# Attention outputs kept transposed, one reciprocal array a batch spread by the loads, head roots on ScalarE, two banks per running maximum

## The chip, the cores and the metric

One core of one Trainium2 chip. The metric is the device time of one launch in microseconds (us), the median of several runs. TensorE, VectorE, ScalarE and GpSimd are called PE, DVE, ACT and POOL in the rows, SyncE is SP; PEld is PE's weight load. SP issues nearly all transfers.

## What is computed

A layer on x of 8 batches x 512 rows x 256 columns, all float32: cross attention over a context of 1601 keys with 16 heads of 16 columns, then a block with causal self attention and four gated experts.

```python
x = x + xattn(layernorm(x), ctx, mask)          # softmax(q k^T / 4) v, heads of 16, @ W_o.T + b_o
# second block, on layernorm(x):
h = rms(x, n1_w)
q, k, v = rms(heads(h @ wq.T), qn_w), rms(heads(h @ wk.T), kn_w), heads(h @ wv.T)
ao = softmax(causal(q k^T / 4)) v @ wo.T        # first 64 columns set to 0
x = x + ao
xf = rms(x, n2_w)
moe = sum over 4 experts of weight * expert(xf) # top 2 of 4, first 64 columns set to 0
return x + moe
```

## The kernel before, in words

The program runs five phases one after the other, each with one hand-written instruction stream per engine. Between phases every engine waits for the others. Streams are tied by semaphores; PSUM is used as rings of banks of 512 float32 columns (class `Ring`, L96 on: a "full" semaphore counted up by the writer, a "free" one by the reader; `acquire` waits for a free bank, `take` for a full one).

**`prepare_phase`** (up to 335 us of the trace) projects queries, keys and values of the cross attention and stores them in scratch memory. The change does not touch it.

**`cross_phase`** (335 to 1556 us). Heads are worked on in groups of four; 8 batches x 4 groups = 32 groups. A group has 13 steps, one for every 128 keys. In a step PE makes four score tiles (`score`, L855, ring of three banks), ACT takes the exponential of each (L1018), and PE multiplies the probabilities of the step before by the values (`products`, L892), which also carry a column of ones, so that row 16 of each head's 32 partitions of the bank `pv` is the denominator. Beside each score PE makes one tile of scores for the maxima of the next group (`chunk`, L840, ring of four banks) on the other half of its rows. DVE reduces each such bank to a maximum per row with one instruction (`unit_max`, L1042; the 66 last columns of four tiles together in L1038). After 52 of them it negates the maxima (`negate`, L1048 to L1051), PE transposes them (`shift_rows`, L866), ACT puts them in place (L991). When a group is over, ACT copies `pv` to SBUF (`outputs`, L998); at the fourth step of the next group PE transposes this back to rows (`natural`, L880, one bank of the maxima ring), and DVE takes reciprocals of the denominators (L1057) and multiplies (L1058). SP stores the result, 128 KB a group. The order of every queue is written out: PE has a score, then a chunk, eight times a step with the products after the second score; the two halves of a unit of maxima are on both sides of the products.

**`self_inputs_phase`** (1556 to 1930 us). One batch after another, with the stages of three batches interleaved by hand on each engine. Per batch: SP loads x and the attention rows (`load_attention`, five transfers); PE transposes the attention rows (`attention_transposed`, L1282) and ACT copies them (L1358); PE projects with W_o (L1289), DVE adds x and bias and computes the two normalisations (L1412 to L1449), each with a root on POOL (L1246, an op to the power -0.5 on 4 columns); PE projects to q, k and v. ACT copies the four tiles of q and k from PSUM (L1358); DVE squares them (L1473), sums them by head (L1476) and POOL raises 128x64 numbers to the power -0.5, once for the keys and once for the queries (`head_root`, L1246). DVE multiplies q and k by these roots (L1483) and by the weight rows (L1488). Then the float32 rows are split into three bfloat16 parts: ACT casts (L242, L246), DVE subtracts for the keys and POOL for the queries (L255). PE transposes the parts (L1109), ACT (six of eight) and DVE (two of eight) copy them out (L1364, L1464).

**`self_phase`** (1930 to 2381 us). As in the cross attention, with 4 steps a group: maxima by DVE (L1766, two instructions a tile, ring of three banks), negation in three parts (L1773 to L1779), PE transposes (L1648), ACT and DVE put them in place (L1732, L1785), scores (L1710, L1713), exponentials (L1749), products (L1679). DVE copies `pv` (L1821); PE transposes it (L1657) after the third maximum of the next group, and DVE has the reciprocal and the product (L1790, L1791) between the third and the fourth maximum.

**`expert_phase`** (2381 us to the end). PE has the experts' products as three float32 passes (L1969 to L1971) and the down projections (L1980). For the next batch it transposes the attention rows (L1930), DVE copies them (L2083), PE projects (L1943), DVE adds (L2090) and normalises. A batch takes 85.6 us.

## Time and profile before

| | us |
|---|---|
| median of 3 runs | 3098.1 (3083.25, 3098.1, 3098.46) |
| the profiled execution, its own time | 3087.73 |
| its span, first to last instruction | 3086.1 |
| busy in the span: PE / DVE / ACT / POOL | 2688.6 / 2038.5 / 1757.6 / 320.0 |
| mean granted PE clock | 0.94 |

In the rows further down a time is us from the start of the span. A line of the timeline gives start, duration, engine, source line, instruction, output, inputs, the shapes, how many instructions are merged, and in brackets how long the engine stood idle before and what ended that.

### The profile page before, as it was taken

Reading aid. Unit: us, or ns where it says so; the run is one execution under the profiler, and the core shown is the slowest. Engines: PE = TensorE matmul, PEld = TensorE weight load, DVE = VectorE, ACT = ScalarE, POOL = GpSimd, SP = SyncE. Lnnn points to the kernel's source line nnn. Section 1 sums busy time; section 2 is a strip of 40 time slices with the busy share of each in tenths; the row PEclk is TensorE's granted clock in tenths of the full one; section 3 lists DMA queues with packets and bytes.
Section 4 is the critical chain, followed back from the end, with each engine's and each line's share of the span. In section 5 each row is a group of like instructions: output and inputs, shape, how many; then the busy total and the mean of one; then the engine's idle time right before and its main releaser. Section 6 shows DMA issues by size and latency. Waiting matters only on the chain. (4 is left out here: it accounts for less than half of the span.)

```text
span 3086.1 us, 50035 instructions
## 1 busy us (share of the span) xinstructions
PE 2688.6 (87%) x16582; PEld 1572.1 (51%) x16582; DVE 2038.5 (66%) x4877; ACT 1757.6 (57%) x3180; POOL 320.0 (10%) x144
## 2 busy tenths in 40 slices
PE   5888799999999999999956774688887899999999
PEld 4666433333333333333335553344444788888887
DVE  3455788999888889999337774778776433333332
ACT  3554178888778888888817766556554222222222
POOL 2111100000000000000027675200000000000000
PEclk9999599999999999999968887799999899999999
DMA  5878913333333333332035433333333000000000
GB/s 211 321 286 310 257 40 68 70 76 64 61 62 62 62 62 71 69 75 47 4 121 170 134 130 123 93 80 85 79 81 97 21 28 28 27 28 27 27 4 11
DMA packets 113718, 283.30 MB, mean 92 GB/s; under 512 B 43843, under 2 KB 70515, under 8 KB 109555
## 3 DMA queue, kind: packets, MB, share of 16 engines
q1 hardware_dynamic: 108531, 266.23, 31.9%
q0 software_dynamic: 5008, 14.96, 1.5%
q8 instruction: 78, 1.28, 0.2%
q14 instruction: 101, 0.83, 0.1%
HBM read 165.30 MB, written 113.34 MB: 90 GB/s over the span
## 5 line engine op out<-in xcount | busy, mean ns | idle before, releaser
L1042 DVE TENSOR_REDUCE cross_mx<-psum 128x1 f32<-128x512 f32 x1536 | 960.4, 684 | 93.8 <-PE psum L840 78.6
L1018 ACT ACTIVATE cross_probs<-psum 128x512 f32<-128x512 f32 (+1 forms) x1664 | 860.8, 604 | 208.0 <-PE psum L855 206.3
L855 PE MATMUL psum<-cross_q_stack,cross_k_stack 50*128 50x512 f32 (+1 forms) x1248 | 493.7, 458 | 42.7 <-ACT cross_probs L1018 38.1
L840 PE MATMUL psum<-cross_k_stack,cross_q_stack 50*128 50x512 f32 (+1 forms) x1536 | 503.9, 418 | 0.4 <-DVE cross_mx L1042 0.4
L855 PEld LDWEIGHTS psum<-cross_q_stack,cross_k_stack 50*128 50x128 f32 (+1 forms) x1248 | 205.4, 181 | 460.9 <-ACT cross_probs L1018 392.9
L2045 ACT ACTIVATE expert_h<-psum 128x512 f32<-128x512 f32 x192 | 114.9, 599 | 444.5 <-PE psum L1971 444.4
L892 PE MATMUL psum<-cross_probs,cross_v_aug 128*17 128x512 f32 (+1 forms) x2496 | 331.0, 602 | 0.4 <-ACT cross_probs L1018 0.4
L1766 DVE CUSTOM_DVE_ANT_0 self_junk<-psum,causal_q 128x128 bf16<-128x128 f32 (+3 forms) x534 | 244.9, 487 | 67.4 <-PE psum L1637 29.1
L1749 ACT ACTIVATE self_probs<-psum 128x256 f32<-128x256 f32 (+3 forms) x512 | 196.4, 440 | 124.6 <-PE psum L1713 122.3
L840 PEld LDWEIGHTS psum<-cross_k_stack,cross_q_stack 50*128 50x128 f32 x1536 | 238.1, 188 | 9.7 <-DVE cross_mx L1042 7.0
L1637 PE MATMUL psum<-self_k_stack,self_q_stack 96*128 96x128 bf16 (+3 forms) x534 | 167.0, 321 | 35.8 <-DMA self_vs<-scratch_vs 19.0
L840 PE MATMUL psum<-kept_k,kept_q 50*128 50x512 f32 (+1 forms) x512 | 175.7, 446 | 12.4 <-DVEq L1030 12.1
L1980 PE MATMUL psum<-kept_down_w,expert_h 128*128 128x192 f32 x1024 | 180.2, 335 | 6.3 <-DVE expert_acc L2155 6.0
L855 PE MATMUL psum<-kept_q,kept_k 50*128 50x512 f32 (+1 forms) x416 | 168.0, 464 | 12.5 <-ACT cross_probs L1018 11.0
L1980 PEld LDWEIGHTS psum<-kept_down_w,expert_h 128*128 128x128 f32 x1024 | 173.4, 196 | 10.2 <-DVE expert_acc L2155 8.6
L1246 POOL TENSOR_TENSOR inputs_head_rs<-inputs_head_ms,half 128x64 f32<-128x64 f32 x16 | 168.7, 10545 | 22.5 <-DVE inputs_head_ms L1477 22.5
L1710 PE MATMUL psum<-self_q_stack,self_k_stack 99*128 99x256 bf16 (+3 forms) x512 | 157.9, 314 | 7.4 <-issue 1.9
L855 PEld LDWEIGHTS psum<-kept_q,kept_k 50*128 50x128 f32 (+1 forms) x416 | 70.7, 184 | 151.2 <-ACT cross_probs L1018 126.6
L2155 DVE SCALAR_TENSOR_TENSOR expert_acc<-psum,expert_lg,expert_acc 128x192 f32<-128x192 f32 x128 | 51.9, 416 | 129.8 <-PE psum L1980 129.8
L1969 PE MATMUL psum<-expert_h_hi,kept_w_hi 128*128 128x512 f32 x320 | 128.8, 402 | 7.5 <-DVE expert_h_lo L2166 7.5
L1241 POOL MEMSET inputs_vs<- 128x1088 f32 x1 | 1.0, 1005 | 1217.1 <-POOLq L708 1217.1
L1970 PE MATMUL psum<-expert_h_lo,kept_w_hi 128*128 128x512 f32 x320 | 127.2, 398 | 0.0
(203 smaller groups left out, 4286.8 us busy)
## 6 DMA issues: line engine op xcount, KB each, us to landing
cross_k_stack<-scratch_k SPq DMA_DIRECT2D x144, 200.2 KB, 7.3
scratch_k<-prep_k_part SPq DMA_DIRECT2D x32, 801.0 KB, 9.3
scratch_q<-prep_q_stack SPq DMA_DIRECT2D x8, 2048.0 KB, 13.3
prep_mask_b<-mask POOLq DMA_DIRECT2D x9, 1601.0 KB, 7.2
scratch_v<-prep_v_aug SPq DMA_DIRECT2D x8, 1768.0 KB, 7.2
self_k_stack<-scratch_ks SPq DMA_DIRECT2D x36, 384.0 KB, 4.2
self_q_stack<-scratch_qs SPq DMA_DIRECT2D x36, 384.0 KB, 4.8
prep_ctx_sb<-ctx_t SPq DMA_DIRECT2D x8, 1601.0 KB, 16.3
```

Source lines behind the costliest of these rows:

```text
L840: last = mm(out, q_stack[g][half(e), r, t * P:(t + 1) * P], k_stack[g][half(e), r, lo:lo + w], start=not masked, stop=True, skip_group_che ...
L855: mm(bank[0:r, :], k_stack[g][half(hh), hh // 2, j * P:j * P + r], q_stack[g][half(hh), hh // 2, :], start=not masked, stop=True, skip_gro ...
L892: last = mm(pv[32 * hh:32 * hh + VW, :], v_aug[g][0:r, j, hh, :], probs[0:r, (g * NKT + j) % SLOTS, hh, :], start=j == 0, stop=j == NKT - 1)
L1018: act.activation(probs[0:r, step % SLOTS, hh, :], bank[0:r, :], ACT.Exp).then_inc(s_sems[1], 1)
L1042: dve.tensor_reduce(mx[:, tt * HG + 2 * pair + e, c:c + 1], bank[:, 0:WIDE], AX.X, ALU.max)\
L1246: pool.tensor_tensor(rs, ms, exponents, ALU.pow).then_inc(sem_out, 1)
L1637: mm(bank[:, 0:w], q_stack[0:PARTS, h, tt * P:(tt + 1) * P], k_stack[0:PARTS, h, 0:w], start=True, stop=True).then_inc(m_sems[0], 1)
L1710: mm(bank[:, 0:S - lo], k_stack[0:ROWS, h, lo:lo + P], q_stack[0:ROWS, h, lo:S], start=True, stop=False)
L1749: act.activation(probs[:, j % 2, hh, 0:S - P * j], bank[:, 0:S - P * j], ACT.Exp)\
L1766: dve.tensor_tensor_reduce(junk[:, (mr.n + mr.before) % 2, 0:w], bank[:, 0:w], causal_q[:, S - w:S], 1.0, -FLT_MAX, ALU.add, ALU.max, mx[: ...
L1969: mm(bank[:, :], high, hi[:, kt, :], start=kt == 0, stop=False)
L1980: last = mm(bank[:, 0:w], src[:, kt, tt * P:(tt + 1) * P], down_w[:, at + kt * w:at + (kt + 1) * w], start=kt == 0, stop=kt == kts - 1)
```

## The change

Five edits. (1) Both attention phases store `pv` as it is, transposed (256 KB a group in place of 128 KB), and the `natural` steps are gone: no transposes by PE, no reciprocal and product per group by DVE. SP gathers the 16 x 512 denominators of a batch into a 128x64 tile (`load_denominators`), DVE takes one reciprocal of it, SP stores it (`store_reciprocals`). The phase that projects the outputs loads them in transposed form with the denominators' reciprocals repeated over 16 partitions by the load (`load_outputs`, four transfers), and DVE multiplies the two (`outputs`, 128x1024); the transposes and copies of the attention rows in the next phases are gone. (2) In the cross phase one DVE instruction reduces the two banks of a unit, and frees both; the chunks are reordered so that the two halves of a unit follow each other around the products. (3) In `self_inputs_phase` ACT squares q and k out of PSUM behind each copy, and takes the square root of the sums by head between its two sets of stack copies; DVE makes a reciprocal and one correction step of it; POOL's two power instructions on heads are gone. (4) The keys' weight row is multiplied into the queries' weight row once, at setup, so that DVE does not multiply the keys by it. (5) Where a ring lost one use, a `skip` keeps its count a multiple of the banks.

```diff
@@ class Ring
+    def skip(self):
+        self.n += 1
@@ setup_phase, vector
-            dve.tensor_scalar(qn, qn, DK ** -0.5, None, ALU.mult).then_inc(dve_setup, 1)
+            dve.scalar_tensor_tensor(qn, qn, DK ** -0.5, kn, ALU.mult, ALU.mult).then_inc(dve_setup, 1)
@@ cross_phase, sync
+                    sp.wait_ge(pv_copied, b * NG + (g + 1))
...
+                        sp.dma_start(scr["o"][ended // NG, ended % NG], o_t[:, g % 2]).then_inc(o_stored[g % 2], 16)
+                    if b > 0 and g == 0:
+                        sp.wait_ge(o_stored[0], 16 * (1 + b * NG // 2 + 1))
+                        sp.wait_ge(o_stored[1], 16 * (1 + b * NG // 2))
...
+                        load_denominators(sp, scr["o"][b - 1], den, den_dma)
+                    if b > 0 and g == 2:
+                        sp.wait_ge(rden_ready, b)
+                        store_reciprocals(sp, scr["rden"][b - 1], den, rden_stored)
@@ cross_phase, tensor: natural() and its calls removed; order of a step
-                        score(sr, g, HG - 1, j, masked)
-                        scored[j] = sr.n
-                        at, units = opened
-                        if units is not None:
-                            chunk(mr, at, units, 0, masked)
...
+                        score(sr, g, HG - 1, j, masked)
+                        beside(mr, HG - 1, units, at, masked)
+                        scored[j] = sr.n
...
+                        score(sr, after[0], 0, after[1], masked)
+                        beside(mr, 0, units, at, masked)
                         if j > 0:
                             products(b, g, sr, j - 1, scored[j - 1])
+                        for hh in (1, 2):
+                            score(sr, after[0], hh, after[1], masked)
+                            beside(mr, hh, units, at + 1, masked)
@@ cross_phase, scalar
-                act.wait_ge(m_sems[0], b * M_U + (M_FIRST + (g - 1) * G_M + 2 * NATURAL_AT + 1))
+                act.wait_ge(o_stored[g % 2], b * (16 * NG // 2) + 16 * (g // 2 + 1))
                 act.wait_ge(pv_done, b * PV_STEPS + (g * NKT + SLOTS))
-                act.activation(o_t[:], pv, ACT.Copy).then_inc(pv_copied, 1)
+                act.activation(o_t[:, g % 2], pv, ACT.Copy).then_inc(pv_copied, 1)
@@ cross_phase, vector
+                turn = (mr.before + mr.n) // 2 % 2
+                mr.take()
+                mr.take()
+                two = psum[:, turn * 1024:(turn + 1) * 1024].rearrange("p (e n) -> p e n", e=2)
...
+                    at_mx = tt * HG + 2 * pair
+                    dve.tensor_reduce(mx[:, at_mx:at_mx + 2, c], two[:, :, 0:WIDE], AX.X, ALU.max)\
+                        .then_inc(m_sems[1], 2)
...
+                        if b > 0 and g == 1 and j == 1:
+                            dve.wait_ge(den_dma, 16 * b)
+                            dve.reciprocal(den, den).then_inc(rden_ready, 1)
@@ new functions
+def load_outputs(sp, outputs, rden, o_raw, spread, sem):
+    for kt in range(KT):
+        groups = outputs[2 * kt:2 * kt + 2].rearrange("g (h r) n -> (g h) r n", r=2 * DK)
+        sp.dma_start(o_raw[:, kt, :], groups[:, 0:DK, :]).then_inc(sem, 16)
+        one_over = rden[kt * H // 2:(kt + 1) * H // 2].unsqueeze(1).to_broadcast([H // 2, DK, S])
+        sp.dma_start(spread[:, kt, :], one_over).then_inc(sem, 16)
+def load_denominators(sp, outputs, den, sem):
+    rows = outputs.rearrange("g (h r) (s n) -> (g h) r s n", r=2 * DK, n=P // 2)
+    sp.dma_start(den, rows[:, DK, :, :]).then_inc(sem, 16)
+def store_reciprocals(sp, rden, den, sem):
+    sp.dma_start(rden.rearrange("h (s n) -> (h s) n", n=P // 2), den).then_inc(sem, 16)
@@ self_inputs_phase, tensor: attention_transposed() removed
+            def project_out(mr, b):
+                pe.wait_ge(o_ready, b + 1)
+                project(mr, m_sems[0], o_raw, wo, D)
@@ self_inputs_phase, scalar
+            def queries_and_keys(sr, slot):
+                for tt in range(TT):
+                    bank = sr.take()
+                    act.activation(qk_slots[:, slot, tt, :], bank, ACT.Copy).then_inc(qk_copied, 1)
+                    act.activation(squares[:, tt, :], bank, ACT.Square).then_inc(s_sems[1], 1)
+            def head_root(b):
+                act.wait_ge(head_in, b + 1)
+                act.activation(head_rs[:], head_ms[:], ACT.Sqrt).then_inc(head_out, 1)
...
                 act.wait_ge(k_stored, 16 * b + 16)
                 stacks(sr, k_stack)
+                if left > 0:
+                    head_root(b + 1)
                 act.wait_ge(q_stored, 16 * b + 16)
                 stacks(sr, q_stack)
@@ self_inputs_phase, vector
+            dve.wait_ge(den_dma, 16 * B)
+            dve.reciprocal(den, den).then_inc(rden_ready, 1)
+            def outputs(b):
+                dve.wait_ge(in_dma, INPUTS * b + INPUTS)
+                dve.tensor_tensor(o_raw, o_raw, spread, ALU.mult).then_inc(o_ready, 1)
...
-                for tt in range(TT):
-                    v.step(dve.tensor_tensor(squares[:, tt, :], qk[:, tt, :], qk[:, tt, :], ALU.mult))
-                v.settle()
...
+            def head_roots(v, b):
+                dve.wait_ge(head_out, b + 1)
+                v(dve.reciprocal(head_rs[:], head_rs[:]))
+                v(dve.scalar_tensor_tensor(head_t[:], head_rs[:], -0.5, head_rs[:], ALU.mult, ALU.mult))
+                v(dve.tensor_tensor(head_t[:], head_t[:], head_ms[:], ALU.mult))
+                v(dve.scalar_tensor_tensor(head_rs[:], head_t[:], 1.5, head_rs[:], ALU.add, ALU.mult))
...
+                if left > 1:
+                    outputs(b + 2)
                 if left > 0:
                     rows_xn(v, b + 1)
                     rows_nat(v, b + 1)
-                dve.wait_ge(k_out, b + 1)
+                dve.wait_ge(qk_copied, b * TT + TT)
+                head_roots(v, b)
                 head_norm(v, u, 1, keys_ready)
@@ self_phase, vector: natural() and its calls removed
+                        if j == 2 and g == 1:
+                            dve.wait_ge(den_dma, 16 * b + 16)
+                            dve.reciprocal(den, den).then_inc(rden_ready, 1)
+                    dve.wait_ge(o_stored[g % 2], b * (16 * NG // 2) + 16 * (g // 2 + 1))
                     dve.wait_ge(pv_done, b * PV_STEPS + ((g + 1) * TT + 2))
-                    dve.tensor_copy(o_t[:], pv).then_inc(pv_copied, 1)
+                    dve.tensor_copy(o_t[:, g % 2], pv).then_inc(pv_copied, 1)
@@ expert_phase: attention_transposed() removed on PE and DVE
+            dve.wait_ge(den_dma, 16 * (B + 1))
+            dve.reciprocal(den, den).then_inc(rden_ready, 1)
...
                 if more:
-                    attention_transposed(mr)
+                    outputs(b + 1)
```

## Rows read from the trace of the kernel before

**Rows 1.** Windows by phase: us, then busy us of PE, PEld, DVE, ACT, POOL; PE clock
```profile
335.00:1556.00 1221.00, 1153.20 (x7428) 439.45 (x7428) 1038.08 (x1827) 952.49 (x1825) 4.09 (x7) 0.97 0.34 66
1556.00:1930.00 374.00, 233.68 (x1536) 179.52 (x1536) 235.90 (x528) 220.25 (x256) 228.20 (x49) 0.78 0.42 140
1930.00:2381.00 451.00, 374.61 (x3242) 182.80 (x3242) 344.14 (x1399) 256.64 (x619) 21.74 (x8) 0.93 0.34 88
2381.00:3086.00 705.00, 662.69 (x3232) 570.36 (x3232) 261.07 (x736) 174.05 (x263) 9.13 (x8) 0.97 0.07 22
```

**Rows 2.** Timeline of ACT in a cross group, the step with the transposes
```profile
797.58 2.14 ACT L1018 ACTIVATE cross_probs<-psum 128x512 f32<-128x512 f32 x4 [0.53 <-PE psum L855]
800.48 2.07 ACT L1018 ACTIVATE cross_probs<-psum 128x512 f32<-128x512 f32 x4 [0.76 <-PE psum L855]
```

**Rows 3.** Timeline of PE in the next step of that group
```profile
802.54 0.49 PE L855 MATMUL psum<-cross_q_stack,cross_k_stack 50*128 50x512 f32 x1
...
803.12 0.40 PE L840 MATMUL psum<-kept_k,kept_q 50*128 50x512 f32 x1
...
803.72 0.49 PE L855 MATMUL psum<-cross_q_stack,cross_k_stack 50*128 50x512 f32 x1 [0.21 <-ACT cross_probs L1018]
...
805.13 0.50 PE L855 MATMUL psum<-cross_q_stack,cross_k_stack 50*128 50x512 f32 x1
```

**Rows 4.** Groups by form: DVE's reduction of one bank (mean ns in fourth place from the end)
```profile
L1042 DVE TENSOR_REDUCE cross_mx<-psum 128x1 f32<-128x512 f32 x1536 | 960.4, 684 | 93.8 <-PE psum L840 78.6
```

**Rows 5.** Timeline: first of DVE's three instructions that negate the maxima
```profile
807.11 0.22 DVE L1048 TENSOR_REDUCE cross_neg<-cross_mx 128x16 f32<-128x64 f32 x1
```

**Rows 6.** Timeline: DVE at the opening of the cross phase, PE at its end
```profile
341.09 14.44 DVE L1042 TENSOR_REDUCE cross_mx<-psum 128x1 f32<-128x512 f32 x24 [4.92 <-PE psum L840]
...
1552.86 1.02 PE L880 MATMUL psum<-identf,cross_o_t 128*128 128x128 f32 x4 [2.57 <-issue]
```

**Rows 7.** Timeline of the self inputs, from one batch to the next
```profile
1736.16 1.72 DVE L1449 SCALAR_TENSOR_TENSOR inputs_nat<-inputs_xn,inputs_rms_rs,row_c 128x256 f32<-128x256 f32 x4 [3.78 <-POOL inputs_rms_rs L1246]
...
1753.01 2.04 ACT L1358 ACTIVATE inputs_qk<-psum 128x512 f32<-128x512 f32 x4
...
1756.71 5.87 DVE L1473 TENSOR_TENSOR inputs_squares<-inputs_qk 128x512 f32<-128x512 f32 x4
...
1765.24 10.55 POOL L1246 TENSOR_TENSOR inputs_head_rs<-inputs_head_ms,half 128x64 f32<-128x64 f32 x1 [3.21 <-DVE inputs_head_ms L1477]
...
1769.33 0.69 DVE L1464 COPY inputs_q_stack<-psum 96x1024 bf16<-96x1024 bf16 x1 [1.67 <-PE psum L1109]
...
1776.80 1.72 DVE L1449 SCALAR_TENSOR_TENSOR inputs_nat<-inputs_xn,inputs_rms_rs,row_c 128x256 f32<-128x256 f32 x4 [3.63 <-POOL inputs_rms_rs L1246]
```

**Rows 8.** Timeline of DVE in the opening, the first and the last batch of the self inputs
```profile
1575.72 1.67 DVE L1449 SCALAR_TENSOR_TENSOR inputs_nat<-inputs_xn,inputs_rms_rs,row_c 128x256 f32<-128x256 f32 x4 [1.12 <-POOL inputs_rms_rs L1246]
...
1616.35 1.72 DVE L1449 SCALAR_TENSOR_TENSOR inputs_nat<-inputs_xn,inputs_rms_rs,row_c 128x256 f32<-128x256 f32 x4 [8.11 <-POOL inputs_rms_rs L1246]
...
1890.58 1.54 DVE L1483 TENSOR_TENSOR inputs_qk<-inputs_qk,inputs_head_rs 128x256 f32<-128x256 f32 x4 [5.20 <-POOL inputs_head_rs L1246]
...
1901.10 1.43 DVE L1483 TENSOR_TENSOR inputs_qk<-inputs_qk,inputs_head_rs 128x256 f32<-128x256 f32 x4 [2.07 <-POOL inputs_head_rs L1246]
```

**Rows 9.** Timeline of DVE in the self attention: two group ends, and what follows
```profile
2142.81 0.69 DVE L1821 COPY self_o_t<-psum 128x512 f32<-128x512 f32 x1 [0.76 <-PE psum L1679]
...
2154.95 0.69 DVE L1821 COPY self_o_t<-psum 128x512 f32<-128x512 f32 x1 [0.76 <-PE psum L1679]
...
2157.03 0.26 DVE L1790 RECIPROCAL self_rden<-psum 128x16 f32<-128x16 f32 x1
...
2157.33 0.42 DVE L1791 TENSOR_TENSOR self_o_nat<-psum,self_rden 128x256 f32<-128x256 f32 x1
```

**Rows 10.** Timeline of PE in an expert batch
```profile
2514.32 1.04 PE L1930 MATMUL psum<-identf,kept_o_nat 128*128 128x128 f32 x8
```

**Rows 11.** Groups by line: the table loads ahead of the experts' activations (L2045)
```profile
L2045 ACT ACT_TABLE_LOAD x24 | 30.8, 1283 | 0.8 <-issue 0.4
```

396 lines of the change are left out of this document (170 added, 226 removed).

## The prediction

> **What bounds the kernel now.** I read the busy times by phase first, because the change touches four phases with different limits [rows 1]. In the cross phase PE is busy for 1153 of 1221 us, DVE for 1038 and ACT for 952; in the self inputs no engine has two thirds of 374 us, so a chain through several engines sets the time; in the self attention PE has 375 and DVE 344 of 451; in the expert phase PE has 663 of 705. A busy share does not say which wait ends last, so I then read the timeline of each phase.
>
> Cross phase: one step takes 2.59 us (802.54 to 805.13, the same score of two steps) [rows 3]. It is a loop of PE and ACT: a score waits for ACT to empty one of three banks (the 0.21 at 803.72), the products follow, the next score is made, ACT's next exponential waits for that one (0.53) [rows 2, 3]. DVE is beside this loop. Self inputs: a batch takes 40.64 us (1736.16 to 1776.80) [rows 7]. DVE waits in it for POOL (3.63), and before that for PE (1.67), which waits for ACT's stack copies. Self attention: a group takes 12.14 us and DVE stands still for 0.76 of it before its copy [rows 9], so DVE's own list is nearly the period. Expert phase: PE.
>
> **The change part by part.** The sum is made against the profiled execution, 3087.7 us.
>
> *Cross phase, transposes of the outputs.* The step with them takes 2.90 us (797.58 to 800.48) where others take 2.59 [rows 2, 3]. So a group loses 0.31 us by them, much less than their work, because the loop has slack for most of it. 32 groups: -9.9 us. DVE's reciprocal and product go too, but DVE is not in the loop: nothing.
>
> *Cross phase, two banks a reduction.* One bank costs 0.684 us [rows 4]. A 256 wide DVE operation takes 0.42 [rows 9], so 256 columns more cost 0.264 and 512 more cost 0.53: the pair takes 1.22 (estimate), below twice 0.684 = 1.37 and above the 1.06 of its columns alone. DVE saves, but that matters only where DVE sets the time. What is new is the dependency: PE had four single banks, now it has two pairs, and a pair comes free only when the whole instruction ends. The pair that is closed beside the score of 803.72 is full at 804.21 and wanted again at 805.71 (803.12 plus 2.59) [rows 3]: 1.50 us, against 1.22 and some 0.1 of semaphores. It fits with 0.2 to spare, and another 0.2 can pass before the score after it is late. After the three instructions that negate the maxima (three of about 0.2, with their waits 0.65) [rows 5] it doesn't fit: the pair behind them comes late by 0.65 less 0.4, so 0.25 us once a group, at most 0.5. 32 groups: +8 us, between 0 and +16.
>
> *Cross phase, ends.* In the opening DVE alone sets the pace: 24 banks in 14.44 us, 0.602 each [rows 6]. A pair takes 1.204 now and 0.602 + 0.533 = 1.135 after; 40 pairs (some shorter): -2.6. At the end, PE's 2.57 of waiting and 1.02 of transposes [rows 6] stand between the last copy and the last store; of these 3.6 I take 3, as the store is twice as large: -3.
>
> Cross phase together: -7.5, from -16 to +5.
>
> *Self inputs, steady batches.* Gone on DVE are the squares, 5.87 us [rows 7], four of the eight products on keys, and on PE and ACT the transposes and copies of the attention rows. The tempting sum is to count these. The chain says no: from nat (1736.16) it goes over DVE's row work and the queries' product, ACT's query casts right behind its copies of 1753.01, POOL's subtractions, ACT's stack copies and PE's transposes to DVE's last stack copy (1769.33), then over DVE's rows to the next nat [rows 7]. The squares lie beside the casts, not in the chain. What changes in it: ACT has four squares more in front of the query casts, at 2.04 / 4 = 0.51 each [rows 7]: +2.0. POOL's subtractions no longer overlap DVE's squares; the squares' 5.87 for what four times the 0.684 of another 512 wide operation [rows 4] would give shows that they disturb each other; I take 0.3 off for POOL's side. DVE's product of outputs and reciprocals, 128x1024: 0.42 plus three times 0.264 is 1.2, with its wait 1.3, and it stands right in front of the rows: +1.3. The wait of 3.63 for POOL falls to the 1.12 that the same instruction waits in the opening, where POOL is free [rows 8], as the small root is no longer behind a power of 10.55 [rows 7]: -2.5. DVE's four small operations for the root replace four 256 wide products: the reciprocal of 16 columns takes 0.26 [rows 9], 128 columns at most 0.36, so 1.1 to 1.4 against 1.4 to 1.7: -0.2. Sum +0.3 a batch, six batches: +2, from -12 to +12.
>
> *Self inputs, ends.* Where no casts hide it the power on POOL is in the path: the first batch waits 8.11, 7.0 more than with POOL free; the last waits 5.20 and 2.07 [rows 8]. These 14.3 us go. The batch before the last has no outputs to multiply and gains 2.5. The new reciprocal of the denominators stands first on DVE and waits for a transfer: +1, and against it PE and ACT start without transposing. Together -15.
>
> *Self attention.* The three operations between two maxima on DVE go: the next maximum after the product of 2157.33 starts 0.8 us later than it could [rows 9]. PE's four transposes go too. Nearly all of DVE's period is its list, but PE also has to feed it, and PE's own gain is the smaller, some 0.6. I take 0.7 a group of 12.14; 32 groups: -22, from -14 (0.45) to -29 (0.9).
>
> *Expert phase.* PE has 0.80 us less a batch (eight transposes, 1.04 from first start to last end, with 0.24 of overlap) [rows 10]; DVE's product (1.3) takes the place of two copies. Seven batches and the start: -6, from -3 to -9. The `skip`s cost one bank of three for a moment, where DVE empties it in time: nothing, at most +2.
>
> *SP.* In each phase its stores now wait for the copy of `pv` and are 256 KB; the loads that they stand in front of are for the next batch: nothing. If a denominator load came late DVE would stand: it is asked for in the first group of a batch and needed in the second, 36 us later in the cross phase, 12 to 24 in the self attention.
>
> Sum: -7.5 + 2 - 15 - 22 - 6 = -48.5, say -48. 3087.7 - 48 is 3040. The median of the runs shown is 10.4 above the profiled execution, which would give 3050; I forecast 3046, between the two.
>
> **The rivals.** (a) *Two banks cost more than two reads.* DVE has to fit two pairs into a step of 2.59, so from 1.30 us a pair on DVE sets the step in place of the loop. At 1.37 back to back, twice 0.684 [rows 4], a step takes 2.74: 0.15 x 416 steps is +62 on the cross phase, and the whole is slower than before: 3100. At 1.34 it breaks even. For it: nothing in this trace reads two banks in one instruction. Against it: today's reads follow each other every 0.602 at the opening [rows 6], so even two full reads come to 1.20. Chance 0.05.
>
> (b) *PE takes over in the self attention and ACT's squares cost their whole 2 us.* The group gains 0.3 (-10), the self inputs' batches lose 1.5 (+9), the negation costs 0.5 (+8 more): -23, so 3072 by the same middle. For it: PE is busy for more of that phase than DVE [rows 1]. Chance 0.15.
>
> (c) *ACT loads a function table again and again.* The self inputs and both attentions have no table load in this trace, the expert phase has them at 1.28 us each [rows 11]. If the square and the root, or the root and the next phase's exponential, take a table in each batch, 8 x 1.28 stand in front of the query casts and 8 x 1.28 in front of the self attention's first exponential: +20, so 3066. The Trainium skill's page "ScalarE: Activation LUTs", section "Table sets: the hidden batching unit", says that exp and sqrt are in different sets while cheap functions are in every set, and advises batching by set. By that rule there is a load at each change of phase at least, and more only if a loop's start can't know which set it has. Chance 0.08.
>
> (d) *More than counted.* Self attention -0.9 a group (-29), the negation free (-8), the self inputs' batches gain 1.5 each: -76, so 3017. Chance 0.10.
>
> (e) *The new loads and stores cancel the gain*: a denominator load or a `pv` store that comes late in each batch, no change. The distances above speak against it. Chance 0.02.
>
> **How the numbers follow.** The forecast 3046 has a chance of 0.60, with its own range 3028 to 3066. To hold eight in ten, with clock differences between runs, the range is 3018 to 3076. A measurement of this kernel can tell about 0.5% (15 us) from no change. Faster by more than that (below 3082.6 against the median): the forecast, (c), (d) and nearly all of (b), 0.92; I say 0.90. Same: the rest of (b) and (e), 0.06. Slower: most of (a), 0.04.
>
> **What would show it.** Right: a cross step still at 2.59 us and no 2.90; a pair reduction at about 1.22; one step a group longer by 0.2 to 0.5 after the negation; a self inputs batch still at 40 to 42 us though DVE's squares are gone; a self group at 11.4; expert batches at 84.8 in place of 85.6. Wrong: PE waiting for `cross_mx` in most steps (a); table loads inside the loops (c); a self inputs batch below 38 us, which would mean that the chain did not run over ACT's casts.

## The result and the profile after

The changed kernel takes 3076.9 us (median of 5 runs, 3067.9 to 3082.7) against 3098.1 before: the ratio of the medians is 0.9933, 95% interval 0.9904 to 0.9962. Eight more runs gave 3074.6, ratio 0.9938 (0.9914 to 0.9961). The profiled execution took 3077.66, its span is 3075.8 us: only 10.3 us shorter than the 3086.1 of before, where 48 were forecast.

The same four stretches as [rows 1] in the changed kernel, cut at its own phase ends (length, busy us of PE, PEld, DVE, ACT, POOL; then PE's granted clock as a share of 2.4 GHz, DMA share, GB/s):

```profile
335.00:1568.00 1233.00, 1184.03 (x7296) 456.11 (x7296) 974.60 (x937) 950.75 (x1825) 4.48 (x8) 0.94 0.35 69
1568.00:1940.00 372.00, 228.46 (x1472) 176.91 (x1472) 208.89 (x504) 230.14 (x281) 56.45 (x32) 0.79 0.44 149
1940.00:2376.00 436.00, 359.26 (x3110) 169.36 (x3110) 326.33 (x1341) 261.29 (x627) 21.73 (x8) 0.92 0.39 104
2376.00:3075.00 699.00, 652.67 (x3168) 560.81 (x3168) 260.57 (x729) 173.99 (x263) 9.08 (x8) 0.97 0.09 27
```

The cross stretch is longer by 12 us though DVE has 63 us less to do there; its clock is 0.94 where it was 0.97. To see where the 10 us come from, both traces are cut at the same events: first reduction of cross scores, first, 32nd and end copy of the cross outputs, first x1 (the first addition of the projected outputs to x), the `nat` of each batch (DVE's last row product of a batch, which PE then projects to q, k and v), first self maximum, last copy of the self outputs. Each piece, as after minus before in us, stands beside its term of the forecast:

| piece | forecast | measured |
|---|---|---|
| cross, opening to the first copy of outputs | -2.6 | +0.7 |
| cross, first to 32nd copy | -1.9 (-9.9 + 8) | -4.5 |
| cross, last group (32nd copy to the end copy) | 0 | **+17.0** |
| cross end to the first x1 | -3 | -3.8 |
| self inputs, first x1 to the `nat` of the second batch | -6 | **+5.8** |
| self inputs, next six batches | -0.5 | **+5.1** |
| self inputs, last batch and way out | -6.5 | -6.0 |
| self attention | -22 | -18.0 |
| expert phase, from the last self copy on | -6 | -5.2 |
| preparation, up to the first reduction | 0 | -1.5 |
| sum | -48.5 | -10.4 |

**The last cross group.** ACT's timeline at the 32nd copy, after, and then before:

```profile
1512.37 0.60 ACT L998 ACTIVATE cross_o_t<-psum 128x512 f32<-128x512 f32 x1
1512.86 3.11 ACT L1018 ACTIVATE cross_probs<-psum 128x512 f32<-128x512 f32 x6
1517.87 2.14 ACT L1018 ACTIVATE cross_probs<-psum 128x512 f32<-128x512 f32 x4 [1.90 <-PE psum L870]
1521.91 2.14 ACT L1018 ACTIVATE cross_probs<-psum 128x512 f32<-128x512 f32 x4 [1.90 <-PE psum L870]
...
1562.13 0.60 ACT L1024 ACTIVATE cross_o_t<-psum 128x512 f32<-128x512 f32 x1 [2.51 <-PE psum L898]
```

```profile
1517.71 0.60 ACT L998 ACTIVATE cross_o_t<-psum 128x512 f32<-128x512 f32 x1
1518.21 3.04 ACT L1018 ACTIVATE cross_probs<-psum 128x512 f32<-128x512 f32 x6
1521.77 2.06 ACT L1018 ACTIVATE cross_probs<-psum 128x512 f32<-128x512 f32 x4 [0.52 <-PE psum L855]
1524.37 2.06 ACT L1018 ACTIVATE cross_probs<-psum 128x512 f32<-128x512 f32 x4 [0.54 <-PE psum L855]
...
1550.43 0.60 ACT L1024 ACTIVATE cross_o_t<-psum 128x512 f32<-128x512 f32 x1 [1.23 <-PE psum L892]
```

After, a step of four exponentials starts every 4.04 us with 1.90 us of waiting for PE; before, every 2.59 to 2.65 with 0.52 to 0.59. From 1516 to 1560 the granted clock is 0.50, that is 1.2 GHz; before it was 1.00 in this group. PE's work there is the same in both kernels but for four transposes. Short falls to 0.50, of 3.4 us, follow the end of other groups too (4 of them before, 6 after), and such a group is 1.2 to 1.4 us longer, in one case 1.8; here the clock does not come back until the group is over.

**The first self inputs batch.** DVE, and SP's issues:

```profile
1603.22 1.22 DVE L1419 TENSOR_TENSOR kept_o_raw<-kept_o_raw,kept_spread 128x1024 f32<-128x1024 f32 x1
...
1613.40 0.17 DVE L1441 TENSOR_SCALAR inputs_ln_ms<-inputs_mv 128x4 f32<-128x4 f32 x1
1624.57 1.23 DVE L1419 TENSOR_TENSOR kept_o_raw<-kept_o_raw,kept_spread 128x1024 f32<-128x1024 f32 x1 [11.00 <-DMA kept_spread<-scratch_rden]
...
1630.07 1.67 DVE L1462 SCALAR_TENSOR_TENSOR inputs_nat<-inputs_xn,inputs_rms_rs,row_c 128x256 f32<-128x256 f32 x4 [1.12 <-POOL inputs_rms_rs L1253]
```

```profile
1611.42 0.39 SPq L1122 DMA_DIRECT2D kept_x_in<-x  x1
...
1613.83 0.60 SPq L1106 DMA_DIRECT2D kept_spread<-scratch_rden  x1
...
1614.96 0.43 SPq L1210 DMA_DIRECT2D kept_w_lo<-scratch_ffn  x1
```

Batches are counted from 0. The product of outputs and reciprocals for batch 2 stands ahead of the rows of batch 1, and its data are asked for only when batch 1's x1 is done, from 1611.42 on: 2.1 us before DVE wants them. DVE stands for 11.00 us. The row work and everything behind it come that much later.

**A steady self inputs batch** (DVE's two `nat`, one batch apart, and the product between; ACT's last square and first query cast; and that cast before, in the batch of [rows 7]):

```profile
1671.12 1.67 DVE L1462 SCALAR_TENSOR_TENSOR inputs_nat<-inputs_xn,inputs_rms_rs,row_c 128x256 f32<-128x256 f32 x4 [1.12 <-POOL inputs_rms_rs L1253]
...
1706.61 1.21 DVE L1419 TENSOR_TENSOR kept_o_raw<-kept_o_raw,kept_spread 128x1024 f32<-128x1024 f32 x1
...
1712.09 1.67 DVE L1462 SCALAR_TENSOR_TENSOR inputs_nat<-inputs_xn,inputs_rms_rs,row_c 128x256 f32<-128x256 f32 x4 [1.12 <-POOL inputs_rms_rs L1253]
```

```profile
1690.79 0.66 ACT L1360 ACTIVATE inputs_squares<-psum 128x512 f32<-128x512 f32 x1
1691.27 1.12 ACT L247 ACTIVATE inputs_q_nat<-inputs_qk 128x1024 bf16<-128x1024 f32 x1
```

```profile
1754.92 1.08 ACT L242 ACTIVATE inputs_q_nat<-inputs_qk 128x1024 bf16<-128x1024 f32 x1
```

40.97 us a batch. The wait for the root is 1.12 as forecast; the product takes 1.21 and the four squares put ACT's query casts later: 20.1 us after `nat` in each steady batch, before between 17.3 and 18.8 and 18.1 on average. Four of the six later batches took 40.96 to 40.98, and the forecast was 40.94; but the one batch of before that it started from, 40.64 [rows 7], was the longest of six that average 39.94.

**Self attention** (DVE's copies of `pv`, and its next maximum; ACT at the same place) and **expert phase** (the same row sum, one batch apart):

```profile
2094.80 0.69 DVE L1834 COPY self_o_t<-psum 128x512 f32<-128x512 f32 x1 [0.62 <-PE psum L1700]
...
2106.12 0.69 DVE L1834 COPY self_o_t<-psum 128x512 f32<-128x512 f32 x1 [0.76 <-PE psum L1700]
...
2117.69 0.69 DVE L1834 COPY self_o_t<-psum 128x512 f32<-128x512 f32 x1 [0.77 <-PE psum L1700]
2121.11 0.42 DVE L1784 CUSTOM_DVE_ANT_0 self_junk<-psum,causal_q 128x256 bf16<-128x256 f32 x1 [2.73 <-issue]
```

```profile
2117.38 1.28 ACT L1766 ACT_TABLE_LOAD   x1 [0.22 <-PE psum L1700]
```

```profile
2774.92 0.42 DVE L2095 CUSTOM_DVE_ANT_0 expert_nat<-kept_x_in 128x256 bf16<-128x256 f32 x1
...
2859.80 0.43 DVE L2095 CUSTOM_DVE_ANT_0 expert_nat<-kept_x_in 128x256 bf16<-128x256 f32 x1
```

Groups take 11.33, 11.33 and 11.56 us in place of 12.14 [rows 9]; the seven groups that cross a batch boundary average 16.07, before 16.0. ACT loads a function table in each batch of the self attention, 8 in all, where before had none; in the self inputs there is one. An expert batch is 84.9 us in place of 85.6.

### The profile page after: what moved, and what is told of

The parts are those of the page before. It is cut to its first block and busy times, and to the rows that moved or that the text cites. A ratio compares the mean times of both kernels' runs of the same rounds, so it can differ in the third digit from the quotient of the medians.

```text
span 3075.8 us, 49103 instructions
## 1 busy us (share of the span) xinstructions
PE 2683.7 (87%) x16190; PEld 1558.5 (51%) x16190; DVE 1929.9 (63%) x3898; ACT 1770.4 (58%) x3213; POOL 148.2 (5%) x128
## 5 line engine op out<-in xcount | busy, mean ns | idle before, releaser
L1044 DVE TENSOR_REDUCE cross_mx<-psum 128x2 f32<-128x1024 f32 x768 | 910.1, 1222 | 167.0 <-PE psum L855 165.4
L855 PE MATMUL psum<-cross_k_stack,cross_q_stack 50*128 50x512 f32 (+1 forms) x1536 | 514.1, 431 | 9.8 <-DVE cross_mx L1044 9.4
L898 PE MATMUL psum<-cross_probs,cross_v_aug 128*17 128x512 f32 (+1 forms) x2496 | 343.5, 624 | 0.0
L1982 PEld LDWEIGHTS psum<-kept_down_w,expert_h 128*128 128x128 f32 x1024 | 172.1, 194 | 11.9 <-DVE expert_acc L2157 10.4
L1973 PE MATMUL psum<-expert_h_hi,kept_w_lo 128*128 128x512 f32 x320 | 126.2, 394 | 0.0
L1667 PEld LDWEIGHTS psum<-self_k_stack,self_q_stack 96*128 96x128 bf16 x534 | 53.3, 100 | 134.0 <-DVE self_mx L1784 87.6
```

What stands on the lines that cost most here:

```text
L855: last = mm(out, q_stack[g][half(e), r, t * P:(t + 1) * P], k_stack[g][half(e), r, lo:lo + w], start=not masked, stop=True, skip_group_che ...
L898: last = mm(pv[32 * hh:32 * hh + VW, :], v_aug[g][0:r, j, hh, :], probs[0:r, (g * NKT + j) % SLOTS, hh, :], start=j == 0, stop=j == NKT - 1)
L1044: dve.tensor_reduce(mx[:, at_mx:at_mx + 2, c], two[:, :, 0:WIDE], AX.X, ALU.max)\
L1667: mm(bank[:, 0:w], q_stack[0:PARTS, h, tt * P:(tt + 1) * P], k_stack[0:PARTS, h, 0:w], start=True, stop=True).then_inc(m_sems[0], 1)
L1973: last = mm(bank[:, :], low, hi[:, kt, :], start=False, stop=kt == kts - 1)
L1982: last = mm(bank[:, 0:w], src[:, kt, tt * P:(tt + 1) * P], down_w[:, at + kt * w:at + (kt + 1) * w], start=kt == 0, stop=kt == kts - 1)
```

## Experiments

All were timed beside runs of the kernel before on the same chip; their medians lay between 3095.7 and 3098.3, and at 3107.4 in the last set (row_first, best_rows, best_rows_wait); the single run beside plain_spread took 3087.5. The sets ran on different chips, so a difference to the 3074.6 below compares two chips, except for product_in_wait, weights_later and squares_dve. The traces also differ where no edit touches them: the first cross reduction comes at 335.6 to 345.0 us, and the first self inputs batch of those with the changed kernel's self inputs takes 44.6 to 47.6 us. So medians a few us apart are not told apart.

### The changed kernel again, and one trace more of before

> The changed kernel as it is, once more, for its spread and as the base of what follows. Theory A: the low clock in its last cross group (granted 0.50 from 1514 us on, steps of 4.04 us in place of 2.59) is the short fall that other group ends have too (4 of 32 in the trace before, 6 of 32 in the one after), and only lasts because that group has no maxima beside its scores; then whether a run has it is chance, and the runs spread over some 17 us (3062 to 3080), and this trace may or may not show it. Theory B: the change causes it (PE has no output transposes in that group any more); then this trace shows it again and no run is below 3067. Both: cross groups of 35.9 us, the wait of 11 us for the spread reciprocals again.

3074.6 us (8 runs, 3071.0 to 3082.6); from the 32nd copy to the end copy 48.5 us, low clock from 1509 us on; DVE waited 10.6 us in the first batch. The fall was in this trace too, and in all but one of the traces below that leave the last group alone (copy to copy 48 to 50 us; 38.6 in plain_spread, where the clock was low for 17 us of the group).

> The kernel before as it is, for a second trace. By theory A about three runs of four have the low clock through the whole last cross group (12 steps at 4.04 in place of 2.59 us, copy to copy 49 to 50 in place of 32.7 us) and take near 3098, the others have it at full clock and take near 3083; the trace shows the one or the other beside its own time. The rival is a run near 3098 whose last group takes 33 us.

```profile
1519.65 0.60 ACT L998 ACTIVATE cross_o_t<-psum 128x512 f32<-128x512 f32 x1
...
1523.96 2.14 ACT L1018 ACTIVATE cross_probs<-psum 128x512 f32<-128x512 f32 x4 [0.78 <-PE psum L855]
1528.00 1.57 ACT L1018 ACTIVATE cross_probs<-psum 128x512 f32<-128x512 f32 x3 [1.90 <-PE psum L855]
```

This execution took 3105.9, and its last group 48.8 us: a fall in the kernel **before**, so the change is not needed for it. Of the 78 runs of before in all sets 16 lie at 3079 to 3088 and 62 at 3089 to 3112. The line between is not sharp, as ten lie at 3087.5 to 3092.2, and only the two traces show the clock itself; but most times are like the second trace's, and the one that the forecast was made against is of the rarer kind. After the change every trace with an untouched last group has the low clock in it. Whether the change makes the fall more frequent, and why it would, is open.

### Work for PE in the last cross group

```diff
             def beside(mr, hh, units, at, masked, last_group=False):
                 if units is not None:
                     chunk(mr, at, units, 1 - hh % 2, masked)
+                elif last_group:
+                    e = 1 - hh % 2
+                    mm(m_banks[hh % 4][:, 0:WIDE], q_stack[NG - 1][half(e), 0, 0:P],
+                       k_stack[NG - 1][half(e), 0, 0:WIDE], start=True, stop=True)
```

> The changed kernel, and in the last cross group, where no maxima are left to be made, PE issues one extra product of the same size beside each score into banks that nobody reads (it adds work and changes no output). Theory A: the low clock of that group lasts because its steps keep PE less occupied than those of other groups, where every fall ends after some 4 us; with the filler the clock is back at 1.00 after one or two steps and the group takes 36 us in place of 49 to 50: -13 to -15 us, about 3060. Rival: the clock there is low for another reason (the stores, or simply one more engine at rest); then the filler makes the group longer, as PE at the low clock has more to do: +10 or more.

> The same filler in the last cross group of the kernel before. Its 25 times lie in two heaps, 5 near 3082 and 20 near 3098; the trace shown of it is from the low heap and has full clock in that group. Theory A: the high heap are runs in which the clock falls there too, so the profiled execution of before understated the gain by some 15 us; with the filler nearly all runs are near 3084. The change then is worth the difference between the two kernels with filler, some -24. Rival: the heaps come from elsewhere; the median stays near 3098.

3054.7 us (3045.6 to 3058.0) after, -20 (ratio to its own before 0.9871, without filler 0.9938); the group takes 32.75 us at a granted clock of 1.00. Before with the same filler: 3085.1, and all 10 runs within 3082.1 and 3088.3, where the runs without it beside them spread from 3081.6 to 3105.4. More matmuls make the group 16 us shorter, so the low clock of that group is what made it long. Between the two kernels with filler, on one chip, the change is worth -30.4 us; the bare medians show -21 to -23, since before had the fall in some runs only.

### Two banks at once, and the order of the chunks

```diff
-                mr.take()
-                mr.take()
-                two = psum[:, turn * 1024:(turn + 1) * 1024]...
-                    dve.tensor_reduce(mx[:, at_mx:at_mx + 2, c], two[:, :, 0:WIDE], AX.X, ALU.max)\
-                        .then_inc(m_sems[1], 2)
+                for e in range(2):
+                    bank = mr.take()
...
+                        dve.tensor_reduce(mx[:, at_mx + e, c:c + 1], bank[:, 0:WIDE], AX.X, ALU.max)\
+                            .then_inc(m_sems[1], 1)
```

> Each bank of maxima is reduced and freed by itself again, in the changed order of the products; everything else as changed. Theory F: DVE stands beside the loop of PE and ACT in the cross phase and the pair costs or saves nothing in steady groups: 35.89 us a group stays within 0.1; the opening, where DVE sets the pace, is 2 to 3 us longer: within 4 us of the changed kernel. Rival (the prediction's): a pair comes free later behind the negation and costs 0.25 us a group; then single reads give 35.65 a group, -8.

> Single reads as before, and the maxima's products in the order of before too (the two halves of a unit on both sides of the products with the values); only the outputs' transposes are gone from the cross phase. The groups took 36.17 us before and 35.58 with single reads in the new order. Theory G (the prediction): the transposes are worth 0.31 a group, so here a group takes 35.86, and the new order alone brings the other 0.28. Rival: the transposes with DVE's two operations are worth the whole 0.59; then a group takes 35.58 here as well, and the order brings nothing. In the median: 3064 by the first, 3055 by the second.

Single reads: 3054.7 us (3046.9 to 3056.2), 20 below the change, with the low clock still in the last group. Groups take 35.58 in place of 35.89 us (medians of 31), 10 us in all. Half of the rest goes with the clock: the six traces with single reads in the new order have no or one short fall at group ends, eight of the ten with pairs 4 to 7 and the other two 2 and 3, at 1.2 to 1.4 us each. Why is open; old_order, with single reads, has 4 again. What is left of the 20 is not explained: between the traces of after_again and single_reads the self inputs, which the edit does not touch, differ by 5 us. The reductions of the changed kernel, and who waited for them (us, times):

```profile
L1044 DVE TENSOR_REDUCE cross_mx<-psum x768: 1161/1225/1229, 339.6 to 1490.6; 128x2 f32<-128x1024 f32 x192
...
  PEld psum L855: 76.1, 189
```

The pair takes 1.222 us, as estimated from [rows 4, 9], and PE's weight loads wait 189 times for it, 76.1 us, of which some 10 reach the groups' time; with single reads they wait 65 times, 21.8 us. ACT's timeline shows where a group of the change (first) is longer than with single reads (second):

```profile
828.83 3.04 ACT L1018 ACTIVATE cross_probs<-psum 128x512 f32<-128x512 f32 x6
832.50 2.06 ACT L1018 ACTIVATE cross_probs<-psum 128x512 f32<-128x512 f32 x4 [0.63 <-PE psum L870]
...
845.48 2.06 ACT L1018 ACTIVATE cross_probs<-psum 128x512 f32<-128x512 f32 x4 [0.54 <-PE psum L870]
848.27 2.06 ACT L1018 ACTIVATE cross_probs<-psum 128x512 f32<-128x512 f32 x4 [0.73 <-PE psum L870]
```

```profile
821.87 3.04 ACT L1018 ACTIVATE cross_probs<-psum 128x512 f32<-128x512 f32 x6
825.44 2.07 ACT L1018 ACTIVATE cross_probs<-psum 128x512 f32<-128x512 f32 x4 [0.53 <-PE psum L870]
...
835.82 2.06 ACT L1018 ACTIVATE cross_probs<-psum 128x512 f32<-128x512 f32 x4 [0.53 <-PE psum L870]
838.42 2.06 ACT L1018 ACTIVATE cross_probs<-psum 128x512 f32<-128x512 f32 x4 [0.53 <-PE psum L870]
```

From 845.48 to 848.27, behind the negation, it is 2.79 us against 2.60, and from the first exponentials to the second 3.67 against 3.57. With the old order as well: 35.80 a group, 3057.8 us. So of the group's 36.17 - 35.89 = 0.28 the transposes (with DVE's two operations) gave 0.37, the new order 0.22 with single reads, and the pairs took 0.31. In the opening it is the other way round: from the first reduction to the first copy before and old_order take 49.1 us, single_reads 50.6, the change 49.75, so the new order takes 1.45 there and the pairs give 0.8 back.

### Self inputs: squares, product, transfers

```diff
-                    act.activation(qk_slots[:, slot, tt, :], bank, ACT.Copy).then_inc(qk_copied, 1)
-                    act.activation(squares[:, tt, :], bank, ACT.Square).then_inc(s_sems[1], 1)
+                    act.activation(qk_slots[:, slot, tt, :], bank, ACT.Copy).then_inc(s_sems[1], 1)
...
+                qk = qk_slots[:, slot]
+                for tt in range(TT):
+                    v.step(dve.tensor_tensor(squares[:, tt, :], qk[:, tt, :], qk[:, tt, :], ALU.mult))
```

> The squares are back on DVE, everything else as changed. Theory E (the chain of the prediction): ACT's four squares stand in front of its query casts with 1.5 to 2 us a batch, DVE's squares of 5.9 us lie beside these casts; a batch goes from 40.97 to about 39.3 us, six times, -10; the first batch loses 2.5 (nothing hides them there): -7 in all. Rival: DVE is late for its own copies of the stacks and a batch stays or grows by up to 2 us: 0 to +12.

3066.1 us (3061.1 to 3069.0), -8.5. A batch from `nat` to `nat`, with the squares on DVE:

```profile
1705.80 1.67 DVE L1461 SCALAR_TENSOR_TENSOR inputs_nat<-inputs_xn,inputs_rms_rs,row_c 128x256 f32<-128x256 f32 x4 [1.12 <-POOL inputs_rms_rs L1253]
...
1725.25 5.87 DVE L1486 TENSOR_TENSOR inputs_squares<-inputs_qk 128x512 f32<-128x512 f32 x4
...
1743.50 1.67 DVE L1461 SCALAR_TENSOR_TENSOR inputs_nat<-inputs_xn,inputs_rms_rs,row_c 128x256 f32<-128x256 f32 x4 [1.12 <-POOL inputs_rms_rs L1253]
```

37.70 us; the six batches after the first take 38.2 on average in place of 40.8, so ACT's squares cost 2.6 us a batch. The 5.87 us of squares on DVE lie beside the casts, as the forecast's chain says. In the trace this is 16 us, in the medians 8.5; beside after_again's trace the preparation is 4.4 us longer and the expert phase 1.8, for no shown reason, which leaves the 10 by which the two executions differ.

```diff
+                if left > 0:
+                    rows_xn(v, b + 1)
                 if left > 1:
                     outputs(b + 2)
                 if left > 0:
-                    rows_xn(v, b + 1)
                     rows_nat(v, b + 1)
```

> The product of outputs and reciprocals stands in the wait for the second root, behind the row work, in place of ahead of it. Theory C: it lies in the chain of a self inputs batch with its 1.2 us, and DVE's wait of 1.12 us in front of the last row products can hold it: a batch 40.97 to about 39.9 us, five or six times, -6; the first batch waits some 3 us less for the transfer: -3; together -9. Rival: what sets the batch is PE or ACT elsewhere; a batch stays at 40.97 and only the first gains.

3065.0 us (3060.8 to 3066.4), -9.6. The first batch is 5 us shorter, later ones 0.3 only. POOL and DVE show why:

```profile
1739.19 1.95 POOL L1253 TENSOR_TENSOR inputs_rms_rs<-inputs_rms_ms,half 128x4 f32<-128x4 f32 x1 [11.82 <-DVE inputs_rms_ms L1457]
```

```profile
1739.05 1.22 DVE L1419 TENSOR_TENSOR kept_o_raw<-kept_o_raw,kept_spread 128x1024 f32<-128x1024 f32 x1
1741.17 1.67 DVE L1462 SCALAR_TENSOR_TENSOR inputs_nat<-inputs_xn,inputs_rms_rs,row_c 128x256 f32<-128x256 f32 x4 [0.90 <-POOL inputs_rms_rs L1253]
```

POOL's root of four columns takes 1.95 us beside DVE's product in place of 1.01. From the product's start to `nat` it is 2.12 us, where the bare wait was 1.12: of the 1.2 us that were to be hidden 1.0 come back.

```diff
+                    pool.wait_ge(in_dma, INPUTS * b + 3 * INPUTS)
...
+                    pool.tensor_tensor(o_raw, o_raw, spread, ALU.mult).then_inc(o_ready, 1)
...
-                if left > 1:
-                    outputs(b + 2)
```

> POOL, idle for 12 us there, makes the product of outputs and reciprocals from the third batch on, behind its second root; DVE's part goes. Theory C: it takes 1.2 us out of DVE's list in each batch (40.97 to about 39.9) and in the first batch DVE doesn't stand for the transfer; PE does, beside DVE's roots and products on keys: 47.5 to about 42: -11 in all. Rival: PE stands as long for the product as DVE did and the rows of the next batch come late: first batch at 46 or more; and DVE's products run slower beside POOL's (DVE and POOL slow each other: a root on 4 columns took 2.06 in place of 1.01 us where DVE's product ran beside it), so a batch stays at 41.

3067.6 us (3065.5 to 3074.2), -7. The first two periods take 78.3 us together in place of 88.9, and steady batches stay at 40.99: the rival holds for those. POOL's product takes 2.34 us and lies beside DVE's `nat`, which takes 3.74 us in place of 1.67; that takes back what DVE no longer multiplies.

```diff
             store_x1(1)
+            sp.wait_ge(in_dma, 3 * INPUTS)
             sp.dma_start(experts["w_lo"]...
```

> The 6.5 MB of the experts' weights are asked for only when the attention rows of the third batch are there. Theory D: the wait of 11.0 us for the spread reciprocals in the first batch is made by the weights' load that is issued right behind them; with it held back the wait falls to about 5 us (the load of these rows alone, asked for 1611.4, over at about 1617): -6. Rival: the transfer of the spread rows itself takes 10 us and more, since it repeats each row 16 times: the wait stays at 11, no change.

> On top of the held back weights: the second operand of the outputs' product is loaded from 128 rows of their own (the attention rows once more, so that the outputs are divided by nothing sensible) in place of 8 rows repeated 16 times; same size, same number of transfers. With the weights held back the wait in the first self inputs batch was still 8.5 of 10.6 us, and the trace has a stretch of some 5 us at half of the DMA engines' time and 160 GB/s. Theory H: the repetition makes that stretch; then it is gone and the wait falls to 4 to 6 us. Rival: the form of the transfer (8 blocks of 16 rows) makes it, as the attention rows have the same form; then stretch and wait stay (8 to 9 us).

weights_later: 3074.6 (10 runs), no change in the median; the wait is 8.52 us, in the traces without this edit and with the same order of work on DVE 9.9 to 11.0, so the weights behind it explain some 2. In its trace, the stretch from 1606 to 1622 us around that load in forty parts (tenths of the DMA engines' time, GB/s):

```profile
DMA  0000009349995699955555555555453099200096
GB/s 0 0 0 0 0 0 143 49 120 364 397 333 172 225 364 394 328 159 164 159 164 164 164 164 164 164 164 189 189 215 123 10 973 486 97 0 0 0 1167 292
```

After a part at 330 to 400 GB/s, 5 us go at half of the engines' time and 160 GB/s. plain_spread loads plain rows in place of repeated ones, so it leaves out the division and its result is not the layer's; one run, 3050.4. Its wait is 8.67 and the stretch is there again, so repetition is not the cause.

```diff
-        groups = outputs[2 * kt:2 * kt + 2].rearrange("g (h r) n -> (g h) r n", r=2 * DK)
-        sp.dma_start(o_raw[:, kt, :], groups[:, 0:DK, :]).then_inc(sem, 16)
-        one_over = rden[...].unsqueeze(1).to_broadcast([H // 2, DK, S])
+        groups = outputs[2 * kt:2 * kt + 2].rearrange("g (h r) n -> r (g h) n", r=2 * DK)
+        sp.dma_start(o_raw[:, kt, :], groups[0:DK]).then_inc(sem, 16)
+        one_over = rden[...].unsqueeze(0).to_broadcast([DK, H // 2, S])
```

> Attention rows and spread reciprocals are loaded in the order 16 rows x 8 heads in place of 8 heads x 16 rows (W_o's rows are laid out to match), everything else as changed. In the changed trace and with plain rows alike a part of these transfers ran at half of the DMA engines' time and 160 GB/s, where the load of x beside them reached over 350. Theory J: an outermost dimension of 8 keeps a transfer on half of the engines; with 16 the four loads take some 3 us in place of 6 to 7, no stretch at half share is left, and the wait in the first self inputs batch falls from 10.6 to 6 or 7 us, about -4 in the median. The Trainium skill's page 'DMA: Bandwidth & Descriptors', section 'Why a DMA increments its semaphore by 16 and not by 1', has this rule: the engines used are the largest number up to 16 that divides the slowest dimension of both access patterns. Rival: 2 KB rows scattered over 128 partitions set the rate whatever the order; share, rate and wait stay.

3069.5 us (3065.4 to 3070.3), 5 below the change, but on a chip where before took 3107.4; the ratio to that is 0.9879. What the edit is worth in time is not settled by this; what it does to the load is. DVE's wait, and the DMA engines from 1600 to 1622 us:

```profile
1617.28 1.22 DVE L1419 TENSOR_TENSOR kept_o_raw<-kept_o_raw,kept_spread 128x1024 f32<-128x1024 f32 x1 [6.03 <-DMA kept_spread<-scratch_rden]
```

```profile
DMA  9400000000000000006479999988999957939649
GB/s 435 198 0 0 0 0 0 0 0 0 0 0 0 0 0 0 0 0 52 47 246 385 410 350 264 298 212 253 309 387 596 909 227 283 778 141 707 283 212 778
```

6.03 in place of 10.6 us, and no stretch at half share ahead of the weights (share 0.8 to 1.0 from 1611.5 us on): the order with 8 outermost was the cause. The Trainium skill's page "DMA: Bandwidth & Descriptors", section "Why a DMA increments its semaphore by 16 and not by 1", says that a transfer uses the largest number of engines up to 16 that divides the slowest dimension of both patterns; the trace agrees, with half of the engines' time at 8 and nearly all of it at 16.

### The table loads

```diff
+            act.activation(probs[:, 0, 0, 0:1], consts["half"][:, 0:1], ACT.Exp)
             act.wait_ge(experts["split_dma"], 16)
```

> The changed trace has 8 table loads of 1.28 us on ACT in the self attention, one at the head of each batch, that the one before has not: the square root leaves another table than the exponential needs. Here ACT makes one exponential of a constant ahead of that phase's loop. Both: then the 8 loads are one, ahead of the loop. Theory I: they were on the path at the batch boundaries, which is why these kept their 16.0 us while other groups fell from 12.14 to 11.33; a boundary goes to about 15, -7 to -10 for the phase. Rival: they lie beside DVE's stop of some 2.7 us at the same place (it waits there for nothing that the trace shows) and cost nothing: boundaries stay at 16, within noise.

3072.2 us (3061.8 to 3080.3). The 8 loads are one; boundaries average 15.5 us, between 13.8 and 16.9, after 16.07 and between 15.3 and 17.0. From first to last copy it is 382.5 us, in the eleven single-edit traces with the 8 loads 382.7 to 386.4. From the first maximum to the last copy it is 416.8, in those eleven 415.1 to 418.2. So no cost of the loads is shown, and at most 4 us are possible. They stand beside a stop of DVE of 2.73 us.

### Together

> Four edits on the changed kernel together: single reads (-20 in the median), the filler in the last cross group (-17 in the trace, where that group fell to the low clock), squares on DVE (-8.5), the product of outputs and reciprocals on POOL (-7). If they add up: 3074.6 - 52 = about 3022. Rival: they meet on DVE, whose list in a self inputs batch grows by the squares, and POOL's product falls beside DVE's squares and slows both; then about 3032.

> The same with the product on DVE in the wait for the second root in place of POOL: it brought -9.6 by itself (-5 in the first batch, 0.3 a batch after that). If the four add up: 3074.6 - 20 - 17 - 8.5 - 9.6 = about 3020; the first self inputs batch still waits some 6 us for the transfer, where the one with POOL's product does not.

> The fastest so far (single reads, filler in the last cross group, squares on DVE, outputs' product on POOL: 3031.7) with the exponential ahead and the weights asked for later. If theory I holds, -8 for the table and -2 for the weights: 3022; by its rival only the weights, 3029 to 3031.

> The fastest so far (3029.1: single reads, filler in the last cross group, squares on DVE, outputs' product on POOL, exponential ahead, weights later) with these loads. POOL waits there 5.7 us for the transfer in the first batch and PE behind it: by theory J -3, 3026; by its rival 3029.

> The same as best_rows with the outputs' product on DVE in the wait for the second root. Its steady batches were shorter than POOL's (37.6 against 39.2 us, 5 batches: -8) and its first batch longer by the wait for the transfer (82.5 against 81.9 over two batches), which theory J shortens. But its self attention had batch boundaries of 17.4 us in the one trace against 16.2. If the batches decide: 3022. By the rival 3030 or more, since the boundaries take it back.

| | median us | runs | ratio to before |
|---|---|---|---|
| best_pool | 3031.7 | 4 | 0.980 (0.976 to 0.984) |
| best_wait | 3035.3 | 4 | 0.981 (0.977 to 0.985) |
| best_all | 3029.1 | 4 | 0.980 (0.976 to 0.983) |
| best_rows | 3027.7 | 4 | 0.975 (0.972 to 0.978) |
| best_rows_wait | 3025.6 | 4 | 0.975 (0.972 to 0.978) |

The four edits of best_pool bring 43 of 52 us, as its rival said, but not for the rival's reason: DVE's squares still take 5.86 us. POOL's product lies beside `nat` again:

```profile
1628.32 2.34 POOL L1271 TENSOR_TENSOR kept_o_raw<-kept_o_raw,kept_spread 128x1024 f32<-128x1024 f32 x1
1628.38 3.74 DVE L1470 SCALAR_TENSOR_TENSOR inputs_nat<-inputs_xn,inputs_rms_rs,row_c 128x256 f32<-128x256 f32 x4 [1.12 <-POOL inputs_rms_rs L1259]
```

This gives batches of 38.6 to 39.6 us. best_wait keeps 37.6 a batch but has boundaries of 17.4 us in the self attention, in place of 16.2; why is open. With the transfers in the new order the two ends cannot be told apart. The last two were timed beside a slower before: their times are 1 to 4 us below best_all, not the 0.5% that the ratios suggest. All of them beat both kernels, by 2.0 to 2.5% of before.

## Why the prediction was wrong

**The base of the sum.** "The sum is made against the profiled execution" and the forecast was put "between the two" 10.4 us apart, as if that were noise. The last cross group of that execution had full clock. The second trace of before has the low one, and most runs of before, judged by their times alone, are like the second. The forecast put no term on the last group; it took some 12 steps at 4.04 in place of 2.59 us, +17. With the filler products, which take this out of both kernels, the change is worth -30, not -48; the other 18 us are the next two steps.

**The first self inputs batch** ("the first batch waits 8.11, 7.0 more than with POOL free", "these 14.3 us go"). POOL's wait of 8.11 us went as forecast, but a wait of 11.00 for the transfer took its place: the batch is 6.9 us longer and not 7.0 shorter. The forecast put the loads at nothing ("the loads that they stand in front of are for the next batch: nothing"). It asked of denominator loads whether they come late, and not of the four loads of `outputs(b + 2)`, which in the first batch have 2.1 us between their issue and their use. Some two of the 11 us are the weights behind, over 4 the loads' outermost dimension; in best_rows_wait, which has both edits, the wait is 1.37 us, where best_wait, with neither, has 5.15.

**Steady self inputs batches**: measured +5.1 for -0.5. The path over ACT's casts was right (squares_dve), and the wait for the root (to 1.12) and the product (1.2 for 1.3) came as forecast; ACT's squares were under-sized, 2.6 by squares_dve for 2.0. That 40.94 met 40.97 was luck: the base was one batch of 40.64, the longest, where the mean was 39.94, so a batch grew by 1.0 and not by 0.3. This makes some 4 of the 5.6 us. The batch before the last gained 1.15 us on the steady ones (39.82), the 1.2 of the product, where 2.5 were forecast; that is the rest.

**Cross phase**: the transposes -0.37 a group for -0.31, the pairs' penalty +0.31 for +0.25 (single_reads; 0.19 behind the negation, 0.10 behind the outputs' copy, which was not named), the pair reduction 1.222 for 1.22. Missing was the order of the chunks, -0.22 a group and +1.45 in the opening, where +0.7 was measured for -2.6. Missing too were two more short falls of the clock, 6 for 4. Rival (a), a pair that sets every step, did not come.

**Self attention**: 0.81, 0.81 and 0.58 a group for 0.7, but the term was multiplied by 32, and the boundary groups, 7 of them, gain nothing: -18 for -22. **Expert phase**: -5.2 for -6, 84.9 us a batch for 84.8.

**The rivals.** Rival (b), 3072, came in one of its three parts: the squares cost their whole 2 us, but a self attention group gained 0.7 and not 0.3, and the negation's pairs cost 0.3 and not 0.5. (Its parts add up to -21.5, not -23, and those of (d) to -74.5, not -76.) Rival (c), table loads again and again, given 0.08, came in half of its mechanism (8 loads of 1.28 us in the self attention, none in the batches of the self inputs) and by exp_ahead cost nothing that can be told from noise, at most 4 us. The Trainium skill's page "ScalarE: Activation LUTs", section "Table sets: the hidden batching unit", has exp and sqrt in different sets: the trace agrees, with 8 loads where the exponentials follow the roots and none there before.

The predicted range ended at 3076, the measured median is 3076.9. In the traces the sum was off by 38 us; the last group (+17), the first self inputs batch (+12) and the steady ones (+5.6) make 34 of them, and only the last had a range of its own. Nearly all that the forecast named as signs of being right came all the same (a step of 2.59, a pair at 1.22, one longer step, a batch at 41, a group at 11.4, an expert batch at 84.8): they test the terms that were in the sum, not those that were left out.

## What to carry to other kernels

Before a sum is made against one profiled execution, look at the spread of the runs: where the trace lies in it, and whether a second trace from the other end has a stretch of another length. For each load that the change adds, take the first iteration as well as the steady one: from its issue to its first use, with the work that stands between. And a term per group is worth as many groups as have that step, not as many as there are.

## What the hardware showed

- A stretch in which PE has less to do beside the scores can keep the low clock to its end, 1.45 us more a step for 12 steps, where a filler of one more matmul a score had 1.00 throughout. In one of the two traces of the kernel before it was 1.00 there without filler. Short falls elsewhere ended after 3.4 us.
- DVE and POOL slow each other: a root of 4 columns on POOL took 1.01 us alone and 1.95 to 2.06 beside a product on DVE; four squares on DVE 2.49 alone and 5.87 beside POOL's subtractions; `nat` on DVE 1.67 alone and 3.74 beside a product on POOL.
- Transfers whose outermost dimension is 8 went at half of the DMA engines' time; with 16 outermost DVE's wait for the same bytes was 4.5 us shorter.
